# Weight split, row scatters and fourth-batch ranking moved within a two-layer attention and expert kernel

### What does this kernel compute?

```python
x = x + _L0_xattn_ref(_layernorm(x), ctx, ctx, mask, ..., 16)      # 16 heads of 64
x = x + _L0_ffn_ref(_layernorm(x), ...)                            # quantised, quantile scale
x = x + _L1_xattn_ref(_layernorm(x), ctx, ctx, ...)                # 16 heads of 8, no mask
x = x + _L1_ffn_ref(_layernorm(x), router_w, w1, w3, w2)

def _L1_ffn_ref(inputs, router_w, w1, w3, w2):
    E, K = 8, 2
    x = inputs.reshape(-1, h)
    top_vals, top_idx = jax.lax.top_k(x @ router_w, K)
    importance = jax.nn.softmax(top_vals, axis=-1)
    one_hot = top_idx[..., None] == jnp.arange(E)
    combine = jnp.sum(jnp.where(one_hot, importance[..., None], 0.0), axis=1)
    gate = jax.nn.silu(jnp.einsum('th,ehf->etf', x, w1))
    up = jnp.einsum('th,ehf->etf', x, w3)
    expert_out = jnp.einsum('etf,efh->eth', gate * up, w2)
    return jnp.einsum('te,eth->th', combine, expert_out)
```

### What was edited?

The masked keys have eight slots instead of four for steps below 20, so that a tile is scored in one round of four matmuls of 64 rows by 512 columns instead of two rounds of 32 rows by 256; from step 20 on it is as before. The high and low parts of the expert weights w1 and w3 are made in steps -3 to 0 (ScalarE, four pieces) and 2 to 9 (GpSimd, eight pieces) instead of 28, 29 and 30, 31. The row scatters of the first region go from step 20 at two a step, from 28 at three and from 33 at four; before it was one a step from 20, three from 29 and four from 32. `rank(3)` and `place(3)` come ahead of pair 0 instead of in pairs 0 and 1, `tables(1)` is cut into three parts in pairs 2 to 4 instead of whole in pair 1, and of the 16 late scatters eight go ahead of pair 0 and one behind every other pair, before they went four behind each of pairs 0 to 3.

```diff
@@ -27,6 +28,11 @@
 W = GRP * P
 
 
+def scored(t):
+
+    return 2 * min(t, NARROW) + 4 * max(0, t - NARROW)
+
+
 def slot_tiles(first, last):
 
     most = (2 * (last - first) * P + EXP * (P - 1)) // P
@@ -205,7 +211,7 @@
         k_all = h0[:, :, :].rearrange("p t d -> p (t d)")
         v_all = w_raw[:, :, :].rearrange("p k n -> p (k n)").rearrange("p (t d) -> p t d", d=D)
         qT1 = cut(P)
-        km = [cs[:, QH * P * r:QH * P * (r + 1)].rearrange("p (j n) -> p j n", j=QH) for r in range(2)]
+        km = [cs[:, HALF * P * r:HALF * P * (r + 1)].rearrange("p (j n) -> p j n", j=HALF) for r in range(2)]
         VC = HALF * 2 * (DK1 + 1)
         vbd = cut(4 * VC).rearrange("p (r b c s n) -> p r b c s n", r=2, b=2, c=HALF, s=2)
         on = cut(2 * D).rearrange("p (r n) -> p r n", r=2)
@@ -482,8 +488,9 @@
             tiles(pool, rows0, TILES + 3)
             def keys1(t, r):
 
-                nc.gpsimd.tensor_tensor(km[r], k_all[:, ds(t * P, P)].unsqueeze(1).to_broadcast([P, QH, P]),
-                                        hmask[:, :].unsqueeze(2).to_broadcast([P, QH, P]), ALU.mult).then_inc(sem("km_ready"), 1)
+                first, slots = (0, HALF) if t < NARROW else (HALF, QH)
+                nc.gpsimd.tensor_tensor(km[r][:, 0:slots, :], k_all[:, ds(t * P, P)].unsqueeze(1).to_broadcast([P, slots, P]),
+                                        hmask[:, first:first + slots].unsqueeze(2).to_broadcast([P, slots, P]), ALU.mult).then_inc(sem("km_ready"), 1)
 
             pool.wait_ge(sem("kv1_ready"), KV)
 
@@ -516,17 +523,17 @@
                     nc.gpsimd.tensor_tensor(x[:, t + 3, :], x[:, t + 3, :], bo[:, :], ALU.add).then_inc(sem("x_biased"), 1)
                 if has(t) and has(t, 2):
 
-                    pool.wait_ge(sem("s1_psum"), 4 * t + 4)
+                    pool.wait_ge(sem("s1_psum"), scored(t + 1))
                     keys1(t + 2, r)
                 if has(t, -4):
 
                     pool.wait_ge(sem("var3_ready"), t - 3)
                     nc.gpsimd.tensor_tensor(st3[:, r, 7:8], st3[:, r, 6:7], mhalf[:, 0:1], ALU.pow).then_inc(sem("rstd3_ready"), 1)
-                if TILES - 2 <= t < TILES:
-
-                    n = t - (TILES - 2)
-                    pool.wait_ge(sem("w_high"), n + 1)
-                    cols = slice(EXP * FF * n, EXP * FF * (n + 1))
+                if 2 <= t < 10:
+
+                    n = t - 2
+                    pool.wait_ge(sem("w_high"), n // 2 + 1)
+                    cols = slice(W * n, W * (n + 1))
                     nc.gpsimd.tensor_tensor(w13l[:, cols], w13e[:, cols], w13h[:, cols].bitcast(fp32), ALU.subtract).then_inc(sem("w_split"), 1)
                 if t == 2:
                     pool.wait_ge(sem("f0_added"), GROUPS)
@@ -538,7 +545,7 @@
 
             def scattered_by(t):
 
-                return min(max(0, t - 20) + 2 * max(0, t - 29) + max(0, t - 32), 2 * PHASES[0][1])
+                return sum(min(2 * BATCH, rate * max(0, t - first)) for first, rate in ((20, 2), (28, 3), (33, 4)))
 
             def scatter_row(t, k):
 
@@ -563,11 +570,16 @@
                     nc.gpsimd.indirect_dma_start(ybuf[:, :], bass.IndirectOffsetOnAxis(ap=xt[:, 2 * x8 + j, D:D + 1].bitcast(i32), axis=0),
                                                  y[:, 2 * q + j, :], None, bounds_check=2 * TOK - 1, oob_is_err=False).then_inc(sem("y_out%d" % q), 16)
 
+            def late_rows(first, last):
+
+                for n in range(first, min(last, 2 * BATCH)):
+                    scatter_row(PHASES[1][0] + n // 2, n % 2)
+
+            late_rows(0, 8)
             for p in range(ALL):
                 scatter_part(p)
-                if p < 4:
-                    for n in range(4 * p, 4 * p + 4):
-                        scatter_row(PHASES[1][0] + n // 2, n % 2)
+                if p % 2:
+                    late_rows(8 + p // 2, 9 + p // 2)
 
 
         @block.scalar
@@ -776,11 +788,11 @@
                 if has(t):
                     act.wait_ge(sem("shifted1"), t + 1)
                     nc.scalar.activation(sm[:, r, :], sm[:, r, :], ACT.Exp, scale=float(1.0 / np.sqrt(DK1))).then_inc(sem("exped1"), 1)
-                if TILES - 4 <= t < TILES - 2:
-
-                    act.wait_ge(sem("we_in"), 16 * 3)
-                    n = t - (TILES - 4)
-                    cols = slice(EXP * FF * n, EXP * FF * (n + 1))
+                if t < 1:
+
+                    act.wait_ge(sem("we_in"), 16 * 2)
+                    n = t + 3
+                    cols = slice(2 * W * n, 2 * W * (n + 1))
                     nc.scalar.copy(w13h[:, cols], w13e[:, cols]).then_inc(sem("w_high"), 1)
 
             tiles_deep(act, step1)
@@ -793,8 +805,9 @@
                     act.wait_ge(sem("up_psum"), p - 1)
                 nc.scalar.copy(xTh[:, 2 * P * (p % 2):2 * P * (p % 2 + 1)], ps[:, 6 + p % 2, 0:2 * P]).then_inc(sem("xh_ready"), 1)
 
+            top_exp(3)
+            copy_ranks(3, 5)
             high(0)
-            top_exp(3)
             for p in range(ALL + 1):
                 if p < ALL:
                     act.wait_ge(sem("up_psum"), p + 1)
@@ -808,8 +821,6 @@
                     if p >= 3:
                         act.wait_ge(sem("down_psum"), p - 2)
                     nc.scalar.copy(hidT[:, (p - 1) % 2, :], ps[:, 4, :]).then_inc(sem("hidT_ready"), 1)
-                if p == 0:
-                    copy_ranks(3, 5)
 
 
         @block.vector
@@ -1190,7 +1201,7 @@
                     nc.vector.tensor_tensor(xt, xt, o_ps[:, P:2 * P], ALU.add).then_inc(sem("x1_added"), 1)
                 if has(t):
 
-                    dve.wait_ge(sem("s1_psum"), 4 * t + 4)
+                    dve.wait_ge(sem("s1_psum"), scored(t + 1))
                     link(nc.vector.tensor_reduce(smx[:, r, :], s_ps.rearrange("p (h k) -> p h k", k=S), AX.X, ALU.max))
                     if has(t, -2):
                         dve.wait_ge(sem("p1T_psum"), t - 1)
@@ -1229,7 +1240,8 @@
                         choose(2, part)
                 if t == 32:
                     place(2)
-                    tables(0)
+                    for part in range(3):
+                        tables(0, part)
 
 
             dve.wait_ge(sem("w1_in"), 16 * 11)
@@ -1287,19 +1299,23 @@
                 nc.vector.tensor_tensor(row[1][:, tiles_b, D + 1], rs[:, 4, :], row[0][:, tiles_b, D + 1], ALU.mult).then_inc(sem("dve_routing"), 1)
                 dve.wait_ge(sem("dve_routing"), 3 * b + 3)
 
-            def tables(turn):
+            def tables(turn, part):
 
                 n, region, base = SLOTS[turn], REGION[turn], BASE[turn]
                 first = sum(SLOTS[:turn])
                 count, ends, other = small[0:1, 0:EXP], small[0:1, 8:8 + EXP], small[0:1, 24:24 + EXP]
-                link(nc.vector.tensor_scalar(count, count, P / 2 - 0.5, 1.0 / P, ALU.add, ALU.mult))
-                link(nc.vector.tensor_scalar(count, count, MAGIC, None, ALU.add))
-                link(nc.vector.tensor_scalar(count, count, MAGIC, None, ALU.subtract))
-                link(nc.vector.tensor_copy(ends, count))
-                for k in (1, 2, 4):
-                    link(nc.vector.tensor_copy(other, ends))
-                    link(nc.vector.tensor_tensor(ends[:, k:EXP], other[:, k:EXP], other[:, 0:EXP - k], ALU.add))
-                link(nc.vector.tensor_scalar(other, count, -float(P), float(region), ALU.mult, ALU.add))
+                if part == 0:
+                    link(nc.vector.tensor_scalar(count, count, P / 2 - 0.5, 1.0 / P, ALU.add, ALU.mult))
+                    link(nc.vector.tensor_scalar(count, count, MAGIC, None, ALU.add))
+                    link(nc.vector.tensor_scalar(count, count, MAGIC, None, ALU.subtract))
+                    link(nc.vector.tensor_copy(ends, count))
+                    return
+                if part == 1:
+                    for k in (1, 2, 4):
+                        link(nc.vector.tensor_copy(other, ends))
+                        link(nc.vector.tensor_tensor(ends[:, k:EXP], other[:, k:EXP], other[:, 0:EXP - k], ALU.add))
+                    link(nc.vector.tensor_scalar(other, count, -float(P), float(region), ALU.mult, ALU.add))
+                    return
                 c3 = cmp[0:1, 0:n * EXP].rearrange("p (i e) -> p i e", e=EXP)
                 at = posc[0:1, 0:n]
                 link(nc.vector.tensor_tensor(c3, above[0:1, 0:n].unsqueeze(2).to_broadcast([1, n, EXP]), ends.unsqueeze(1).to_broadcast([1, n, EXP]), ALU.is_ge))
@@ -1314,6 +1330,7 @@
             tiles_deep(dve, step1)
             for part in range(3):
                 choose(3, part)
+            place(3)
 
             def low(p):
 
@@ -1346,9 +1363,8 @@
                     for j in range(2):
                         ins = nc.vector.tensor_scalar(y[:, 2 * q + j, :], ps[:, 5, P * j:P * j + P], xt[:, 2 * x8 + j, D + 1:D + 2], None, ALU.mult)
                     ins.then_inc(sem("y_ready"), 1)
-                if p == 1:
-                    place(3)
-                    tables(1)
```

(30 more changed lines are left out.)

### What does the profiler show before the change?

One profiled execution on the slowest core, in us unless ns is written; L12 is line 12 of the kernel. 1 busy time (PEld: TensorE's weight loads), 2 busy tenths in 40 slices (PEclk: granted clock), 3 DMA queues, 4 the chain that ended last, 5 costly groups with the idle time before them and its releaser, 6 DMA issues.

```text
span 999.1 us, 19085 instructions
## 1 busy us (share of the span) xinstructions
PE 770.6 (77%) x6067; PEld 574.0 (57%) x6069; DVE 678.7 (68%) x1754; ACT 493.7 (49%) x941; POOL 445.6 (45%) x519
## 2 busy tenths in 40 slices
PE   5699999999999997235673369999996306789992
PEld 5577777777777775212251236766674205678772
DVE  2867777777777777767888677788867414334463
ACT  2465566556655654007730757888856102334440
POOL 0535554555455545100000056555856761775563
PEclk9899999999999999557876559999957557989996
DMA  9622232222322100200002010000000111232274
GB/s 239 151 59 58 58 74 71 57 57 73 69 57 57 31 4 1 85 0 0 1 0 84 1 42 3 1 2 3 15 13 17 44 51 47 76 85 81 68 201 126
DMA packets 77161, 54.00 MB, mean 54 GB/s; under 512 B 10363, under 2 KB 73086, under 8 KB 76704
## 3 DMA queue, kind: packets, MB, share of 16 engines
q1 hardware_dynamic: 72480, 44.53, 17.7%
q0 software_dynamic: 4608, 8.54, 2.6%
HBM read 23.50 MB, written 30.59 MB: 54 GB/s over the span
## 4 chain that ended last, share of the span: by engine, by line
PE 56%; DVE 15%; issue 11%; POOL 7%; ACT 7%; DMA 3%; SPq 1%; DVEq 0%; POOLq 0%; ACTq 0%
PE ps L1457 6%; PE ps L1416 6%; PE ps L1444 5%; PE ps L1402 4%; POOL rows L552 4%; PE ps L1403 3%; PE ps L1404 3%; PE ps L1434 3%; PE ps L1433 3%; PE ps L1435 3%; PE ps L1607 2%; DVE cs L993 2%; PE ps L1707 2%; PE ps L1509 2%; PE ps L1683 1%
## 5 line engine op out<-in xcount | busy, mean ns | idle before, releaser
L563 POOL DMA_INDIRECT parts<-h x80 | 79.8, 997 | 67.0 <-DVE h L1347 49.7
L458 POOL TENSOR_TENSOR sm<-sm,sinv 128x1024 f32<-128x1024 f32 x32 | 60.9, 1904 | 92.1 <-DVE sinv L955 92.1
L903 DVE COPY ctxT<-ps 64x1024 f32<-64x1024 f32 x64 | 78.5, 1227 | 33.5 <-PE ps L1435 32.9
L485 POOL TENSOR_TENSOR cs<-h,hmask 128x512 f32<-128x512 f32 x32 | 33.1, 1036 | 151.8 <-DVE col L1120 145.7
L597 ACT COPY wide<-ps 128x512 f32<-128x512 f32 x128 | 75.1, 587 | 49.1 <-PE ps L1404 44.6
L455 POOL TENSOR_TENSOR sm<-sm,smx 128x1024 f32<-128x1024 f32 x32 | 60.9, 1904 | 79.2 <-DVE smx L935 79.2
L604 ACT COPY ctxT<-ps 64x1024 f32<-64x1024 f32 x64 | 64.4, 1006 | 48.7 <-PE ps L1435 44.7
L1402 PE MATMUL ps<-x_high,split_a 128*128 (+1 forms) x256 | 82.3, 321 | 6.6 <-ACT xnT L591 4.9
L1322 DVE TENSOR_TENSOR cl_ring<-ps,ch_ring 128x256 fp32r<-128x256 f32 x40 | 17.0, 424 | 93.9 <-ACT ch_ring L794 93.9
L1444 PE MATMUL ps<-ident,sm 128*128 128x128 f32 x512 | 74.3, 293 | 4.3 <-POOL sm L458 3.1
L1403 PE MATMUL ps<-x_low,split_a 128*128 (+1 forms) x256 | 73.3, 286 | 0.0
(11 more groups left out here) (263 smaller groups left out, 2157.9 us busy)
## 6 DMA issues: line engine op xcount, KB each, us to landing
rows<-filler SPq DMA_DIRECT2D x28, 660.0 KB, 5.6
h<-rows SPq DMA_DIRECT2D x80, 66.0 KB, 1.9
cs<-parts SPq DMA_DIRECT2D x8, 512.0 KB, 4.9
ctxT<-in_ctxT SPq DMA_DIRECT2D x2, 1024.0 KB, 10.0
ctxT<-in_ctxT SPq DMA_DIRECT2D x1, 2048.0 KB, 7.5
ctxT<-in_we SPq DMA_DIRECT2D x2, 1024.0 KB, 6.5
out<-x_sb SPq DMA_DIRECT2D x8, 256.0 KB, 2.7
parts<-h POOLq DMA_INDIRECT x80, 2.3
```

What stands on the lines that cost most here:

```text
L563: nc.gpsimd.indirect_dma_start(ybuf[:, :], bass.IndirectOffsetOnAxis(ap=xt[:, 2 * x8 + j, D:D + 1].bitcast(i32), axis=0), y[:, 2 * q + j, ...
L903: nc.vector.tensor_copy(vp[64 * s:64 * s + 64, r, b, :], v_ps[64 * b:64 * b + 64, :]).then_inc(sem("v_dve"), 1)
```

### What were the times without the change?

| What | Value |
|---|---|
| Time, median of three runs | 1004.6 us (1000.59 to 1004.86) |
| The profiled execution's own time | 1000.93 us |
| Its span | 999.1 us |
| Busy: TensorE, VectorE, ScalarE, GpSimd | 77%, 68%, 49%, 45% |
| Second attention layer, first and last score reduction (L1194) | 594.15 and 752.65 us |
| A step of it, starts of L1194 at full clock | 646.68, 651.52, 656.38 us |
| Granted clock 728 to 744 us; starts of L1194 there | 0.50; 731.75, 739.90 us |
| One w13 split on GpSimd (L530), one copy on ScalarE (L784) | 4.50 us, 1.88 us, two of each |
| TensorE busy from 790 to 820 us | 2.15 us |
| GpSimd busy from 790 to 820 us | 22.91 us |
| TensorE busy in 840:860, 860:880, 880:900, 900:920 | 17.27, 13.63, 17.57, 19.83 us |

### What was expected?

The prediction took GpSimd to set the wait before the first expert pair and to fill the attention steps; 2 - 10 - 6 - 2 = -16 us, taken as -14 for unseen waits, gave 990 us, range 977 to 1002.

### What happened to the run time?

Run time went down by 2.8%.

The changed kernel takes 975.25 us (median of four runs, 971.39 to 977.2) against 1004.73 us in the same series of runs; the ratio is 0.9715 with a 95% interval of 0.9668 to 0.9762. The profiled execution has a span of 973.2 us, 25.9 us less than that of before.

What follows compares the result with a forecast made beforehand.

Steps and rivals of the forecast that it cites:

- spread late scatters give about 2 us: Expert pairs: spreading the late scatters was to give about 2 us beyond the 5 to 6 us from VectorE's hold.
- The hold of VectorE in pair 1: Pair 1: place(3) and tables(1) hold VectorE; placed in the gap or cut in three, they give back 5 to 6 us.
- The wait for the row scatters: Between place(2) and the first transposes of pair 0: some 37 us in place of 47, 10 us less.
- Later attention steps: GpSimd loses 6 to 7 us from step 20, moved splits return 6 to 7; place(2) ends 1 to 3 us later.
- the rival that the forecast had named: From step 20, GpSimd-bound stretch idles TensorE, clock stays 0.50, steps take 8 us, about 1012 us; slower given 0.08.
- One score round: Attention steps: one round instead of two frees TensorE time, but ScalarE's chain sets a step, so nothing was counted.
- The allowance: Whole kernel: the summed -16 us was taken as -14 for unseen waits.

### Why was the prediction right in direction and wrong in size?

The forecast was 990 us, 14 less than before, with a range down to 977; the measured time is 975.25, 29.5 less. Below, a step of the expert pairs is the time from the Silu of one pair to that of the next (it runs on ScalarE, once for each pair), and the late scatters are the 16 that write the rows of the fourth batch.

**Main cause of the outcome.** About 18 of the 25.9 us between the two profiled executions come from the stage of the 40 expert pairs, 146.0 us before and 128.2 after, and about 11.6 from the wait ahead of it. In the pair stage GpSimd's queue held two things: the part scatters, which write a pair's results to DRAM and must land before its row buffer is reused, and the 16 late scatters, put four behind each of the first four pairs. With that order alone put back into the changed kernel the pair stage took 140.9 us instead of 128.2, and the profiled span was 985.9 us instead of 973.2. These 12.7 us and the 5.5 us of the hold of VectorE below make up the 18. With all changes of the pair stage, and nothing else, in the kernel before, it took 129.0 us and the whole was 2.2% faster than before (1.4 to 2.9%).

**The step that failed: "spread late scatters give about 2 us".** They gave 11 to 13 us: 12.7 by the order put back, and in the kernel before the three steps from pair 9 to pair 12 took 21.0 us, after 9.7. The forecast had TensorE's unsteady busy time, 13.6 of 20 us from 860 to 880 us, in its table and did not ask what it waited for. The sum was to be had from the trace of before: a scatter every 1.28 us, 16 late ones and the ten of pairs 0 to 4, is 33 us of GpSimd's queue from the first part scatter at 844.2 us; so the parts of pair 4 leave GpSimd at about 877 us and the load of pair 12, which reuses that buffer, cannot begin before they have landed. Its transposes started at 882.25 us, after the third of three waits for row loads (1.40, 4.14 and 3.02 us). The load of GpSimd by the parts alone (2.6 us of scatters in a step of 3.2) hides this: what counts is how much stands in front of one certain scatter.

**The hold of VectorE in pair 1: right.** 5 to 6 us were forecast for taking place(3) and tables(1) out of it. The step from the Silu of pair 2 to that of pair 3 was 8.7 us before and is 3.2 after. In the timeline of before (L803 the Silu):

```profile
836.92 0.60 ACT L803 ACTIVATE sm<-ps 128x512 f32<-128x512 f32 x1 [1.76 <-PE ps L1685]
...
845.64 0.60 ACT L803 ACTIVATE sm<-ps 128x512 f32<-128x512 f32 x1 [7.25 <-PE ps L1685]
```

It was 8.7 us too with only the late scatters moved, and 3.2 with the late scatters put back into the changed kernel: a cost of its own, 5.5 us.

**The wait for the row scatters: right, term by term.** The forecast left 17 scatters of the first region behind place(2), 8 us until the first and 5 to 6 us for the load, 37 us in all from its end to the first transposes. It is 35.7 us (781.8 to 817.5), 47.4 before: 17 scatters, the first 7.7 us after place(2), the last at 811.03 us, and 6.5 us from there to the transposes. Before, 30 were left. With the schedule of the scatters changed alone, the time from the end of place(2) to the Silu of pair 0 fell from 52.1 to 40.7 us.

**Later attention steps: right in sign by luck, wrong in reason.** place(2) was to end 1 to 3 us later: GpSimd would fill the steps, lose 1 to 3 us in steps 2 to 9 and 6 to 7 us from step 20 on by the scatters, and moving the weight splits away would give 6 to 7 us back. It ends 4.4 us later, but none of these terms shows. The first 20 steps became 2.1 us shorter. From the score reduction of step 20 to the end of place(2) three kernels with the steps of before, the kernel before among them, took 82.6, 83.9 and 86.2 us; with only the schedule of the scatters changed it was 85.6 us, and with the splits moved too, but four key slots, 83.8. With eight key slots below step 20 it is 91.7 to 91.8 us in three kernels. GpSimd doesn't set those steps. TensorE does, at the lower of its two clock levels (granted clock 0.50, 1.2 of 2.4 GHz). Windows of before, then of after (length, busy us of TensorE, its weight loads, VectorE, ScalarE and GpSimd, granted clock, DMA share, GB/s):

```profile
692.00:712.00 20.00, 17.98 (x228) 13.44 (x225) 16.88 (x40) 14.69 (x39) 12.97 (x17) 0.91 0.04 12
712.00:724.00 12.00, 11.11 (x164) 7.86 (x160) 11.21 (x34) 10.41 (x31) 9.70 (x13) 1.00 0.04 13
724.00:748.00 24.00, 23.46 (x215) 18.16 (x213) 16.11 (x40) 13.23 (x36) 13.37 (x17) 0.57 0.04 13
```

```profile
692.00:712.00 20.00, 19.64 (x169) 14.31 (x168) 10.68 (x27) 11.82 (x32) 13.53 (x17) 0.55 0.06 22
712.00:724.00 12.00, 11.56 (x171) 9.04 (x167) 11.31 (x32) 9.78 (x26) 9.15 (x12) 1.00 0.06 20
724.00:748.00 24.00, 22.43 (x196) 17.07 (x196) 18.14 (x49) 12.73 (x36) 17.74 (x23) 0.56 0.07 21
```

After, the clock is mostly at 0.50 from 692 to 712 us too, where it had come back before; GpSimd is idle for a third of that stretch. This is the effect of the rival that the forecast had named, in a small dose, but not its cause: there are steps of 7 to 8 us at half clock, 6.8 us more in all between steps 20 and 31, yet no GpSimd-bound stretch left TensorE idle. How eight slots below step 20 bring it about stays open.

**One score round: nothing, as counted, or nearly, in the first 20 steps.** They are 2.1 us shorter; with four slots put back they were 2.0 us longer again, but place(2) ended 6.7 us earlier, by the steps behind. GpSimd's 5 us of work in steps 4 to 9 cost no step: it fell behind and used up the lead that its buffers gave it.

**The allowance.** The forecast took 2 us off the gain for unseen waits; the unseen wait was one that the change removed. The remaining 3.6 us between 25.9 and 29.5 lie in the profiled execution of before, which was one of its faster ones (1000.93 us against a median of 1004.73).

### What carries over to other kernels?

In a queue that serves two purposes in order, don't judge by the engine's average load: take the item that frees a buffer, count what stands in front of it, and add the queue up from its first item to the load that waits. Where a stage shows a dip in the busy time of its main engine, find the wait in the trace before sizing a change that touches that queue; here 13.6 of 20 us busy was part of an 11 us stall behind three waits for row loads. Work without a deadline goes into the wait ahead of the stage or thinly between, but not at a rate above the engine's spare time: one scatter behind every pair (3.84 us of GpSimd in a step of 3.2) shortened the pair stage by 5.2 us only, with waits for row loads back in later pairs. And read the steps behind the changed ones too: a shape that saved 2 us in the first 20 steps came with 8 us more in those that follow than with the old shape.

### What did the runs show of the hardware?

**The granted clock after a stop.** In both kernels TensorE stops for about 1.4 us at place(0) (1.46 us up to 693.74 before, 1.33 us up to 690.22 after) and the granted clock falls from 1.00. Before it is back at 1.00 from 700 us; after it stays at 0.50 from 692 to 708 us with TensorE busy 3.88 to 4.00 us of every 4. All three profiled kernels with eight key slots below step 20 show the long stretch, a granted clock of 0.54 to 0.55 from 692 to 712 us. Of the five profiled with four slots throughout, four have 0.91 there and steps of 5.1 and 4.6 us behind step 20; the fifth, with the attention steps of the kernel before, has 0.74 and steps of 5.5 and 7.2 us, so the shape of the work alone does not settle it. Why a busy TensorE stays at the lower level so long was not settled.

**GpSimd and VectorE in each other's way.** In the kernel before, a weight split ran on GpSimd from 756.90 for 4.50 us, and a small VectorE operation with two SBUF inputs stretched from 0.22 to 2.79 us, until the split had ended:

```profile
756.90 4.50 POOL L530 TENSOR_TENSOR w_low<-ctxT,split_cd 128x2048 fp32r<-128x2048 f32 x1
...
758.69 2.79 DVE L1255 TENSOR_TENSOR absb<-absb 128x64 f32<-128x64 f32 x1
```

The Trainium skill, GPSIMD Engine Reference, section Specifications, says that GpSimd's SBUF interfaces are shared with VectorE, with contention for VectorE instructions with two SBUF inputs; the trace agrees (0.22 against 2.79 us). After the change, with pieces of 1.27 us and longer key products, the normalisation on VectorE (0.34 us undisturbed) takes 0.65 to 1.22 us in steps that hold a weight piece.

**What a scatter costs GpSimd.** Most indirect DMAs keep GpSimd for 0.97 us with 0.30 us to the next. The Trainium skill, DMA: Bandwidth & Descriptors, section SWDGE vs HWDGE vs iDMA, says that for DMAs issued from GpSimd its own cores compute the descriptors in software; the trace fits this in that GpSimd itself is busy for 0.97 us of each; what it does in them no run here shows.
